# Gaps of some hundred bytes in SBUF around the operands of the 512-wide matmuls of a Mamba-2 layer

### What is the reference?

```python
proj = hidden_states @ in_proj_w.T              # 1024 x 512 by 512 x 18560
gate, hBC, dt = jnp.split(proj, [INTER, INTER + CONV_DIM], axis=-1)
...                                              # causal conv, silu, chunked scan -> scan_out
xg = scan_out * jax.nn.silu(gate)
xr = xg.reshape(b, L, G, INTER // G)
xr = xr * jax.lax.rsqrt(jnp.mean(xr * xr, axis=-1, keepdims=True) + EPS)
normed = xr.reshape(b, L, INTER) * norm_weight
return normed @ out_proj_w.T                     # 1024 x 8192 by 8192 x 512
```

### What was edited?

Six unused tiles are put between existing ones. All tiles of `before` from `x_hi` to `w_lo` hold a multiple of 512 bytes in each partition, so `x_hi`, `x_lo`, `w_hi` and `w_lo` begin at the same address modulo 512. With the gaps (112 float32 are 448 bytes, 64 are 256, 32 are 128), `w_hi` begins 448 bytes behind that place and `w_lo` 896, which is 384 modulo 512; the third gap brings the sum to 1024, so what follows keeps its place modulo 512. In the last stage `g_hi` lies 256 and `g_lo` 192 bytes from `x_hi` modulo 512, and `o_hi1` and `o_lo1` 128, so that `g_hi` is 128 and `g_lo` 64 from them. Nothing else is changed.

```diff
             w_raw = sb("w_raw", [P, 2, KT, P])
+            gaps = [sb("gap0", [P, 112])]
             w_hi = sb("w_hi", [P, 2, 2, KT, P], F32R)
+            gaps.append(sb("gap1", [P, 112]))
             w_lo = sb("w_lo", [P, 2, 2, KT, P], F32R)
+            gaps.append(sb("gap2", [P, 32]))
             warm = sb("warm", [P, 1])
...
             g_raw = sb("g_raw", [P, BATCH, KG, SEQ])
+            gaps = [sb("gap3", [P, 64])]
             g_hi = sb("g_hi", [P, 4, KG, CH], F32R)
+            gaps.append(sb("gap4", [P, 112]))
             g_lo = sb("g_lo", [P, 4, KG, CH], F32R)
             g_sq = sb("g_sq", [P, 2, KG, CH])
             g_red = sb("g_red", [P, 2, CH])
+            gaps.append(sb("gap5", [P, 112]))
             o_hi = [o_hi0, sb("o_hi1", [P, KG, HID], F32R)]
             o_lo = [o_lo0, sb("o_lo1", [P, KG, HID], F32R)]
```

### Where does the old version spend its time?

The page is one execution under the profiler, slowest core; times in us unless marked ns, Lnnn a source line. Parts: engine busy times, 40 slices in busy tenths (PEclk is TensorE's granted clock), DMA queues, the critical chain, the costliest instruction groups (busy, mean ns, idle before and its releaser), DMA issues. The chain is left out here.

```text
span 1614.2 us, 28676 instructions
## 1 busy us (share of the span) xinstructions
PE 1593.4 (99%) x10460; PEld 1350.7 (84%) x10460; DVE 1206.4 (75%) x2040; ACT 1199.6 (74%) x2348; POOL 818.2 (51%) x495
## 2 busy tenths in 40 slices
PE   8999999999999999999999999999997999999999
PEld 6788888888888888888888888888886888888887
DVE  6877667676776777676776767676767899988886
ACT  4675688888888888888888888888887454444442
POOL 2253377676767677676767677776765000000000
PEclk9999999999999999999999999999999999999999
DMA  3022355555464645555464645455456633443321
GB/s 127 27 91 66 115 160 185 175 167 193 154 205 147 203 155 180 181 171 189 154 206 149 202 154 188 172 170 189 156 219 224 243 127 130 156 157 110 125 105 53
DMA packets 125899, 253.43 MB, mean 157 GB/s; under 512 B 8768, under 2 KB 44736, under 8 KB 123584
## 3 DMA queue, kind: packets, MB, share of 16 engines
q1 hardware_dynamic: 125760, 251.59, 45.4%
HBM read 212.76 MB, written 38.80 MB: 156 GB/s over the span
## 5 line engine op out<-in xcount | busy, mean ns | idle before, releaser
L59 PE MATMUL bank<-x_hi,w_hi 128*128 128x512 f32 x1152 | 462.3, 401 | 0.0
L61 PE MATMUL bank<-x_hi,w_lo 128*128 128x512 f32 x1152 | 449.6, 390 | 0.0
L60 PE MATMUL bank<-x_lo,w_hi 128*128 128x512 f32 x1152 | 448.5, 389 | 0.0
L260 DVE SCALAR_TENSOR_TENSOR hs<-bank,par,hs 128x511 f32<-128x511 f32 (+2 forms) x384 | 287.1, 748 | 176.1 <-ACT hs L252 167.1
L885 ACT ACTIVATE em<-rows,cs_tok 128x128 f32<-128x128 f32 x1024 | 312.0, 388 | 3.8 <-DMA rows<-cs_rows 3.8
L1035 POOL TENSOR_TENSOR cg<-grow,c_ch 128x768 f32<-128x768 f32 x128 | 295.7, 2335 | 3.5 <-DMA grow<-cs_grow 3.5
L157 POOL TENSOR_TENSOR w_lo<-w_raw,w_hi 128x1024 fp32r<-128x1024 f32 x73 | 223.7, 3064 | 105.5 <-ACT w_hi L153 105.4
L61 PEld LDWEIGHTS bank<-x_hi,w_lo 128*128 128x128 f32 x1152 | 216.3, 188 | 46.3
L60 PEld LDWEIGHTS bank<-x_lo,w_hi 128*128 128x128 f32 x1152 | 217.1, 188 | 40.7 <-issue 0.5
L59 PEld LDWEIGHTS bank<-x_hi,w_hi 128*128 128x128 f32 x1152 | 217.0, 188 | 40.5 <-issue 0.5
L1026 POOL TENSOR_TENSOR xw<-xd,to_end 128x384 f32<-128x384 f32 x128 | 104.1, 835 | 258.8 <-DVE xd L953 258.8
(11 more groups left out here) (167 smaller groups left out, 2729.8 us busy)
## 6 DMA issues: line engine op xcount, KB each, us to landing
rows<-cs_rows SPq DMA_DIRECT2D x128, 512.0 KB, 5.6
grow<-cs_grow SPq DMA_DIRECT2D x128, 384.0 KB, 7.1
w_raw<-w_pairs SPq DMA_DIRECT2D x73, 512.0 KB, 5.0
gated<-yg SPq DMA_DIRECT2D x128, 256.0 KB, 6.1
g_raw<-gated SPq DMA_DIRECT2D x15, 2048.0 KB, 8.1
cb<-w_out SPq DMA_DIRECT2D x16, 1024.0 KB, 7.1
cb<-x SPq DMA_DIRECT2D x4, 512.0 KB, 5.3
x_plus_ffn<-m_sb SPq DMA_DIRECT2D x8, 256.0 KB, 2.0
```

What stands on the lines that cost most here:

```text
L59: pe.matmul(out, a_hi, b_hi, start=first, stop=False)
L60: pe.matmul(out, a_hi, b_lo, start=False, stop=False)
L61: return pe.matmul(out, a_lo, b_hi, start=False, stop=last)
L260: dve.scalar_tensor_tensor(dst[:, back:], bank[:, 0:SEQ - back], now[:, TAPS - 1 - back:TAPS - back], dst[:, back:], ALU.mult, ALU.add).th ...
```

### How fast was the old version?

| | |
|---|---|
| time, median of 2 runs | 1616.22 us (1614.98 to 1617.46) |
| the profiled execution's own time | 1616.02 us |
| its span | 1614.2 us |
| TensorE matmuls busy | 1593.4 us, 99% |
| VectorE, ScalarE, GpSimd busy | 75%, 74%, 51% |
| projection matmuls, 512 wide (x against the ring) | 3 lines x 1152 |
| output matmuls, 512 wide (last stage) | 6 forms x 256 |
| one 512-wide matmul's record, mean | 389 to 405 ns |
| one 128x128 weight load's record, mean | 188 to 192 ns |

### What happened to the run time?

The kernel now needs 1.7% more time.

The kernel with the gaps takes 1642.81 us (1642.54 to 1643.08), 1.017 times the kernel before (interval 1.0153 to 1.0187): 26.6 us slower.

The account below looks back on a forecast made before the run. TensorE was taken to bound the kernel, busy 1088.99 of 1099.00 us; 10 ns of 4992 matmuls are 50 us, a small handover loss leaves 44: 1616 - 44 = 1572 us, 1556 to 1622 us in 8 of 10 cases.

Parts of the forecast that it names:

- the pace of the 512-wide matmuls: Projection (3456 matmuls) and last stage (1536): only this pace, or a new wait, was said to be able to move the end.
- the guess that distance zero: 512-wide matmuls: distances of zero or nearly zero let weight load and stream read one SBUF place; pace falls to about 217 ns.
- The 13.5 ns: Part of each 226.8 ns interval of 512-wide matmuls not streaming; at best 67 us over 4992 matmuls would be given back.
- the scan's 128-wide matmuls: Scan: 16 matmuls in 0.87 us, 54.4 ns against 53.3 of streaming, so an overhead near 1 ns was held possible.
- The row that should have decided: First stage, weights at a small remainder from x: 11 intervals in 2.56 us, 233 ns each; read as pace not fixed.
- The way to slower that was named: Every other remainder costs 6 ns more than distance zero, times 4992: 30 us, 1646 us; slower by over 2% had chance 0.13.

### Why was the prediction wrong?

The forecast was 1572 us, 44 us faster; measured were 1642.81 us, 26.6 us slower. It was right that TensorE bounds the kernel and that only the pace of the 512-wide matmuls could move the end: they take 4992 of the 10460 matmul instructions, TensorE is 99% busy before and after, and the loss lies in their two stretches (projection +22.5 us, last stage +4.6 us).

The step that failed is the guess that distance zero, modulo 512 bytes, between streamed operand and loaded weights is a collision, so that 64 bytes or more would bring the pace from 227 towards 217 ns and save 44 us. The runs show the opposite sign. Distance zero is the best of all distances tried: 227.3 ns in the projection; with the change 234.4. In two kernels whose weight blocks step through several distances, groups at zero went at 228 to 229 ns and groups at 32, 64, 96, 160, 320 and 480 bytes at 233.3 to 234.0.

The main cause of the loss is that the change took the streamed operands (`x_hi`, `x_lo`) and the loaded ones (`w_hi`, `w_lo`) off their common place modulo 512. Two runs show it. With all tiles shifted by 448 bytes together, so that every operand stands elsewhere but all distances stay, the kernel took 1615.97 us, as before. With x alone shifted, the weights and their writers left where they were, it took 1632.13 us, 16.2 us more.

The 13.5 ns by which a matmul at distance zero exceeds its 213.3 ns of streaming (512 columns at 2.4 GHz) were taken for something that a gap could remove. No kernel's mean in the projection fell below 227.3 ns, and the settled pace at distance zero is 226.7, so at every distance tried some 13 ns or more stay; what they are, no run here tells. That the scan's 128-wide matmuls go within 1.1 ns of streaming did not carry over to the 512-wide float32r form.

The row that should have decided was in the trace before: in the first stage, where the weights lie behind a one-column tile and so at a small remainder from x, the same matmuls went at 233 ns against 227. It was read as a sign that distances of zero and near zero are both bad. The way to slower that was named, that every other remainder costs the same 6 ns, 30 us, 1646 us, came out within 4 us of the measured 1642.81; it deserved more weight, since it needed no distance that the trace had not shown. That its time came so near is partly luck: the price was not the same everywhere, 7.1 ns in the projection and about 2.8 in the last stage.

Why the size differs stays open. Moving the whole ring by 448 bytes cost 6.4 us, moving `w_lo` alone by as much 12.8 us, both gaps of the change together 22.5 us in the projection; and the same pair of distances, made by moving x, cost 16.2 us with the last stage's share. So `w_hi` and `w_lo` standing at unlike places seems to cost as well; how the 22.5 us divide between distance and unlikeness stays open, as no run moved both by 384. What the traces do show is that the starts within a group fall into a repeating pattern. In the third stage of the kernel before, a group settles at 227 ns throughout, after 2 intervals or after 7. With the whole ring moved the intervals come to 226, 229 and 232 ns in turn, a row as long as the three matmuls of one product; with `w_lo` alone moved, in three of four groups to a row of twelve from 224 to 241; with the change to a row of nine from 226 to 240. So what one matmul takes depends on those before it, and not on its own distance alone. This fits a row of loads and streams that falls into step only when their addresses run alike, but that both read SBUF in each other's way is inferred, not shown: no kernel here streams without loading weights.

The Trainium skill, SBUF — State Buffer, section "SBUF: two separate sides", says of the engine side that only the port pair shared by VectorE and GpSimd causes contention and that TensorE never waits on anyone. No run here shows TensorE waiting for another engine at such a port, so none speaks against that. Its own pace is another matter: it went from 227.3 to 234.4 ns by addresses alone, with the other engines doing the same work.

The Trainium skill, TensorE: Matmul & The Clock Gate, section "Wait — 56ns, not 53.3ns?", gives back-to-back matmuls N columns at 2.4 GHz plus about 2.5 ns, 215.7 ns at 512. The trace does not agree for this float32r form with a weight load for each matmul: at a granted clock of 1.00 it shows 226.7 ns where the pace is settled.

### What carries over to other kernels?

Where TensorE is bound by back-to-back 512-wide float32r matmuls with a new weight load for each, keep streamed operands and weights at one common remainder modulo 512 bytes, as tiles of multiples of 512 bytes do by themselves. The price seen here for other layouts is 2 to 7 ns of 227 for each matmul. A one-column tile between them already breaks it, and the first stage, which has one, goes at 233 ns; that moving this tile would bring 227 there was not tried. Before padding for a suspected conflict, compare groups that already differ in distance in the trace, and put several distances into one kernel, where neighbouring groups tell the difference in a single run. A pair of distances is not enough to foresee the size, so measure the layout that is to be used.

### What had not been expected of the hardware

- A displacement of one of three operands slows all three matmuls: with `w_lo` alone moved by 448 bytes, those during which `w_hi` is loaded, at distance zero, also go at 231 and 233 ns instead of 227.
- The two sides of zero are not alike: 64 bytes behind x cost 6 ns (233.3), 64 bytes ahead, which is 448, cost 1.9 ns (229.2), in kernels that differ in the padding of blocks as well.
- The pace settles: at distance zero the third stage of the kernel before comes to a steady 227 ns after 2 or 7 intervals, and the kernel with blocks 32 bytes longer after about 10 intervals at 231 ns. With displaced operands it settles in a repeating row of unlike intervals instead, as 226, 229 and 232 ns with the whole ring moved by 448 bytes.
